# A vision tower on one core: two TensorE steps in halves, and the next image's projections one quad later

### What does this kernel compute?

```python
h = einsum('bnk,ek->bne', patches, W) + b + pos_embed
# attention on layernorm(h): D = 64, 8 heads of 8, a bias per key and head
q, k, v = (xn @ Wq + bq, xn @ Wk + bk, xn @ Wv + bv)      # by head
scores = einsum('bihd,bjhd->bhij', q, k) / sqrt(hd) + col_bias
out = einsum('bhij,bjhd->bihd', softmax(scores), v) @ Wo + bo
h = h + out
# 8 experts, the two best per token, gelu between w1 and w2
h = h + moe(layernorm(h))
```

### Which lines change?

The embedding (8 chunks of the tokens, two matmul passes each) is split into chunks 0 to 3 in quad 1 and 4 to 7 in quad 3; before, all of it was in quad 2. The output projection is split likewise over quads 16 and 18; before, all of it was in quad 18. The two transpositions, the two Q and K projections and the V projection go from quads 7 to 11 to quads 8 to 12; `sq` (norms of Q and K) stays in quad 14 and `flag` in quad 19. TensorE signals a halved step after its last half, and VectorE handles it in the quad of the last half. The evacuations keep their quads. The stage of the experts still runs its output projection whole.

```diff
@@ -46,8 +46,10 @@
 EVAC_SLOTS = {8 * g + 7 + LAG: g for g in range(3)}
 LAST_EVAC_SLOT = LAG - 1
 
-AUX_SLOTS = {2: ["embed"], 7: ["norm_t0"], 8: ["norm_t1"], 9: ["qk0"], 10: ["qk1"], 11: ["v"], 14: ["sq"],
-             18: ["out_proj"], 19: ["flag"], 23: ["post_t"], 25: ["router"], 31: ["combine_t"]}
+AUX_SLOTS = {1: [("embed", 0)], 3: [("embed", 1)], 8: [("norm_t0", 0)], 9: [("norm_t1", 0)], 10: [("qk0", 0)],
+             11: [("qk1", 0)], 12: [("v", 0)], 14: [("sq", 0)], 16: [("out_proj", 0)], 18: [("out_proj", 1)],
+             19: [("flag", 0)], 23: [("post_t", 0)], 25: [("router", 0)], 31: [("combine_t", 0)]}
+HALVED = ["embed", "out_proj"]
 PREP = ["embed", "norm_t0", "norm_t1", "qk0", "qk1", "v", "sq", "flag"]
 POST = ["out_proj", "post_t", "router", "combine_t"]
 ROUTER_EXP_BLOCK = 52
@@ -81,11 +83,15 @@
 
 
 def steps_of(slot, prep, post):
-    return [s for s in AUX_SLOTS.get(slot, []) if (prep and s in PREP) or (post and s in POST)]
+    return [(s, n) for s, n in AUX_SLOTS.get(slot, []) if (prep and s in PREP) or (post and s in POST)]
+
+
+def is_last(step, part):
+    return part == 1 or step not in HALVED
 
 
 def aux_order(prep, post):
-    return [s for slot in range(QUADS) for s in steps_of(slot, prep, post)]
+    return [s for slot in range(QUADS) for s, n in steps_of(slot, prep, post) if is_last(s, n)]
 
 
 
@@ -553,12 +559,14 @@
 
         def tensor_steps(pe):
 
-            def aux_step(step, n, done, drained):
-
-                pe.wait_ge(aux_drained, drained) if not (isinstance(drained, int) and drained == 0) else None
+            def aux_step(step, n, done, drained, part=None):
+
+                chunks = range(NCH) if part is None else range(part * NCH // 2, (part + 1) * NCH // 2)
+                if drained and chunks[0] == 0:
+                    pe.wait_ge(aux_drained, drained)
                 if step == "embed":
                     pe.wait_ge(x_loaded, 16 * (n + 1))
-                    for c in range(NCH):
+                    for c in chunks:
                         last = pe.matmul(aux[:, c * D:(c + 1) * D], xT[:, c * P:(c + 1) * P], w_tok[:, :],
                                          start=True, stop=True)
                 elif step in ("norm_t0", "norm_t1"):
@@ -614,7 +622,8 @@
                         last = pe.transpose(aux.bitcast(BF16)[:, c * P:(c + 1) * P],
                                             comb_parts[:, 2 * c:2 * c + 2, :, :].rearrange("p t a e -> p (t a e)"),
                                             ident_bf[:, :])
-                last.then_inc(aux_filled, 1)
+                if chunks[-1] == NCH - 1:
+                    last.then_inc(aux_filled, 1)
 
             return aux_step
 
@@ -1222,7 +1231,9 @@
                             fallback(b, 0, flag)
                         if slot == 16:
                             fallback(b, 1, flag)
-                        for step in steps_of(slot, not last, not first):
+                        for step, part in steps_of(slot, not last, not first):
+                            if not is_last(step, part):
+                                continue
                             filled = aux_base(b) + order.index(step) + 1
                             if step in PREP:
                                 prep_step(step, b + 1, filled, st)
@@ -1341,9 +1352,10 @@
                             pe.wait_ge(aug_loaded[q // 16], 16 * AUG_DMAS * (b + 1))
                             fallback(b, q // 16, flag)
                         scores(b, q)
-                        for step in steps_of(q, not last, not first):
+                        for step, part in steps_of(q, not last, not first):
                             i = order.index(step)
-                            aux_step(step, b + 1 if step in PREP else b - 1, aux_base(b) + i + 1, aux_base(b) + i)
+                            aux_step(step, b + 1 if step in PREP else b - 1, aux_base(b) + i + 1, aux_base(b) + i,
+                                     part if step in HALVED else None)
                         if q >= LAG:
                             values(b, q - LAG)
                         elif not first:
```

### What does the profiler show before the change?

How to read it: one execution, slowest core, us unless ns; L and a number is a source line. 1 busy time by engine, 2 the same in 40 slices (tenths; PEclk the granted TensorE clock), 3 DMA queues, 4 the chain that set the end, 5 groups by cost and what they waited for, 6 DMA issues and landing times. The chain is left out here.

```text
span 1251.6 us, 23570 instructions
## 1 busy us (share of the span) xinstructions
PE 1148.2 (92%) x8722; PEld 340.5 (27%) x8738; DVE 737.3 (59%) x1953; ACT 1038.0 (83%) x1124; POOL 117.8 (9%) x128
## 2 busy tenths in 40 slices
PE   2269999999999999999999999999999999899998
PEld 2022222222232323232222232222222212323222
DVE  8734365656666666666666666666666633665554
ACT  0059999999999999999999999999999999554553
POOL 4303010101010101000101010101010100000000
PEclk9999999999999999999999999999999999899999
DMA  1133131313131313131313131313131320013221
GB/s 39 52 78 81 37 87 40 88 40 88 40 88 40 88 40 88 40 88 41 88 41 87 40 87 40 88 40 89 40 88 31 88 57 10 25 37 87 72 63 47
DMA packets 61673, 75.96 MB, mean 61 GB/s; under 512 B 25989, under 2 KB 31109, under 8 KB 61533
## 3 DMA queue, kind: packets, MB, share of 16 engines
q1 hardware_dynamic: 59452, 73.78, 23.1%
q10 hardware_dynamic: 1600, 0.27, 0.1%
q0 software_dynamic: 480, 0.06, 0.1%
HBM read 37.47 MB, written 36.49 MB: 59 GB/s over the span
## 5 line engine op out<-in xcount | busy, mean ns | idle before, releaser
L1108 ACT ACTIVATE probs<-psum 128x1024 f32<-128x1024 f32 x1024 | 951.3, 1099 | 47.0 <-PE psum L1291 46.2
L1307 PE MATMUL psum<-probs,VA 128*32 128x512 f32 x4096 | 546.5, 606 | 8.1 <-DVE oT L1176 7.4
L1291 PE MATMUL psum<-QA,KA 54*128 54x512 bf16 x2048 | 349.6, 386 | 33.6 <-ACTq L1127 10.2
L1291 PEld LDWEIGHTS psum<-QA,KA 54*128 54x128 bf16 x2048 | 81.4, 93 | 535.9 <-ACT probs L1108 493.6
L1143 ACT ACTIVATE probs<-psum,b 128x1024 f32<-128x1024 f32 x64 | 71.1, 1114 | 81.4 <-PE psum L1360 75.1
L1307 PEld LDWEIGHTS psum<-probs,VA 128*32 128x32 f32 x4096 | 82.6, 108 | 139.8 <-issue 105.7
L1176 DVE STREAM_TRANSPOSE oT<-psum 128x512 f32<-128x512 f32 x64 | 45.8, 715 | 122.9 <-PE psum L1307 122.2
L1244 DVE TENSOR_TENSOR probs<-probs,psum 128x1024 f32<-128x1024 f32 x64 | 78.1, 1221 | 66.4 <-PE psum L1370 57.7
L1360 PE MATMUL psum<-m_x,w 64*128 64x512 f32 x256 | 73.3, 651 | 1.5 <-ACT probs L1143 1.5
L1384 PE MATMUL psum<-probs,w 128*64 128x512 f32 x256 | 70.0, 626 | 0.4 <-DVE probs L1244 0.4
L1108 ACT ACT_TABLE_LOAD x1 | 1.3, 1283 | 72.2 <-issue 72.2
(11 more groups left out here) (182 smaller groups left out, 906.7 us busy)
## 6 DMA issues: line engine op xcount, KB each, us to landing
QA<-q_parts_d SPq DMA_DIRECT2D x64, 192.0 KB
KA<-k_parts_d SPq DMA_DIRECT2D x64, 192.0 KB
q_parts_d<-qk_parts SPq DMA_DIRECT2D x32, 192.0 KB, 2.5
k_parts_d<-qk_parts SPq DMA_DIRECT2D x32, 192.0 KB, 2.7
xT<-in_xT SPq DMA_DIRECT2D x16, 256.0 KB, 3.5
q_parts_d<-qk_parts SPq DMA_DIRECT2D x32, 128.0 KB, 2.6
k_parts_d<-qk_parts SPq DMA_DIRECT2D x32, 128.0 KB, 2.6
x_d<-x2T SPq DMA_DIRECT2D x16, 256.0 KB, 2.0
```

The costliest lines, as they stand in the source:

```text
L1108: nc.scalar.activation(probs[:, k % PROB_BUFS, :], score_buf(buf_of(k)), ACT.Exp).then_inc(exped, 1)
L1291: last = pe.matmul(score_buf(buf_of(k))[:, (g % 2) * BANK:(g % 2 + 1) * BANK], KA[rows_of(h, SCORE_ROWS), h // 2, jt * P:(jt + 1) * P], QA ...
L1307: last = pe.matmul(o_acc[32 * g:32 * g + 32, :], VA[:, jt, h, :], probs[:, k % PROB_BUFS, (g % 2) * BANK:(g % 2 + 1) * BANK], start=(jt == ...
```

### What were the times without the change?

| what | before |
|---|---|
| median of 3 runs (lowest to highest) | 1252.64 us (1251.94 to 1253.59) |
| profiled execution: its time / its span | 1253.5 us / 1251.6 us |
| TensorE (PE) busy | 1148.2 us, 92% of the span |
| ScalarE (ACT) busy | 1038.0 us, 83% |
| VectorE (DVE) busy | 737.3 us, 59% |
| 1024 exps on ScalarE (line 1108): busy / idle ahead of them | 951.3 us / 47.0 us, 46.2 of it behind TensorE's scores (line 1291) |
| embedding (line 562) / output projection (line 604) on TensorE, 16 images | 33.7 us / 33.2 us |

### Faster or slower?

Run time went up by 0.79%.

The changed kernel takes 1262.62 us (1261.06 to 1263.29), the one before 1252.29 us (1251.81 to 1253.59), each the median of four runs. The ratio is 1.0079 with a 95% interval of 1.0062 to 1.0097: it is slower by some 10.3 us, 0.8%. The profiled executions differ by 8.8 us in span.

The account below looks back on a forecast made before the run. The prediction took ScalarE's exps to set the pace in the attention stage. It added 14 images at +1.0 us, first and last roughly cancelling: 1252.6 + 14 = 1266.6, rounded to 1266 us, range 1257 to 1270.

Parts of the forecast that it names:

- ScalarE's exps set the pace: Attention stage: one exp takes 0.92 us, a quad 1.85 us, with TensorE a little ahead.
- the halves can win only parts of its gaps: ScalarE's gaps, attention stage: no work is removed, so only parts of 1.76 us per image can be won.
- it stands still only behind the embedding and the output projection: ScalarE in the attention stage: stands still 0.78 us after the embedding and 0.98 us after the output projection.
- the chain on VectorE would be as long after the change as before: V projection's end to evacuation's end: 12.91 us before; a V projection 1.85 us later moves the evacuation to about 550.45.
- the values of quad 18 start late whatever the halves save ahead of them: Quad 18: values can't start before 550.5, 1.0 us later than before, whatever the halves save.
- the 1.0 us per image: Values of quad 18, and the next scores after them, come late: +1.0 us for each of 14 images.
- The slack behind the evacuation: Before the change: evacuation from 547.90 to 548.60, covered by the output projection until 549.61; values behind it started at 549.54.
- VectorE work without a break: After the V projection: VectorE works without a break, ends its chain for `sq` and only then transposes, from 547.90.
- the embedding wins about nothing: Quads 1 to 3: TensorE waits about 0.4 us for quad 1's evacuation, so halving the embedding wins about nothing.
- the first and last images cancel: Attention stage: the effects on the first and last images were expected to roughly cancel, adding nothing to the sum.
- 14 x 1.0 us: Whole kernel: +1.0 us for each of the 14 images with both kinds of steps, 14 us added to 1252.6.

### Why the direction was right and the sizes were not

The main cause of the 10.3 us is that the projections moved one quad later take VectorE's chain with them. The evacuation of the value sums in quad 17 stands behind that chain, and the values of quad 18 now wait for it in every image. They start 0.10 us after it ends, where before they started 1.38 us after it in the mean. Two runs show it: with the later projections alone the kernel took 1267.8 us, and with the whole change in place, but the last two instructions of that VectorE chain put off until after the evacuation, it took 1250.5 us; the kernel before took 1253.2 us beside them.

In what follows, "behind" is the time by which ScalarE falls behind its own pace, one exp in 0.917 us, and an image is one of the 14 that have both kinds of steps.

- That ScalarE's exps set the pace, and the halves can win only parts of its gaps, held. With the output projection in halves and nothing else changed, the kernel took 1246.0 us: there ScalarE falls 0.64 us behind per image instead of 1.09 us. That it stands still only behind the embedding and the output projection was not so: behind the Q, K and V projections it falls 1.38 us behind too, but by the same amount in both kernels.
- That the chain on VectorE would be as long after the change as before, held: 12.47 us against 12.43 us in the mean, from the take-over of the V projection to the end of the evacuation.
- That the values of quad 18 start late whatever the halves save ahead of them, held for what lies between the V projection and quad 18. With the output projection in halves ScalarE fell 0.44 us behind in quad 16 and 1.10 us in quad 18, 1.54 us together; with the later projections alone and that step whole it fell 1.57 us behind in quad 18. It did not hold for the embedding, which lies ahead of the V projection: what its halves save, 0.15 us per image, brings the V projection and so the evacuation forward.
- **The step that failed in size is the 1.0 us per image.** It measured 0.44 us. The slack behind the evacuation was read from one image, 0.94 us, and that image has the least slack of the 14: most had 1.28 or 1.50 us, the mean is 1.38 us. Nor did VectorE work without a break: in the image that was read it waited 0.84 us for GpSimd within its chain, in the other images 0.47 or 0.48 us. From the means the sum comes out: the V projection came 1.66 us later within the image, the chain took 0.04 us more, and 1.38 - 0.10 = 1.28 us of slack was there to take it up, which leaves 0.42 us.
- **That the embedding wins about nothing was wrong too**, by a little. TensorE did wait for the evacuation of quad 1, which the embedding in halves no longer covers, for 0.42 us, but over quads 1 to 3 ScalarE fell 0.74 us behind instead of 0.89 us. This is most of why the V projection came less than a full quad later.
- **That the first and last images cancel was wrong.** The last gained 0.45 us, the first lost 2.87 us. The first has no output projection to stand between evacuation and values, so it had no slack before either, and TensorE's wait there grew from 0.47 to 3.30 us. VectorE's chain was longer in it, 13.46 us where it was 12.32 us before, and right behind the wait, where TensorE's granted clock was down to 0.64, ScalarE lost another 1.1 us. So 6.1 + 2.87 - 0.45 = 8.5 us stands where 14 x 1.0 us was forecast. That the time fell into the range of 1257 to 1270 us is partly luck: one step was too large, and another left out a loss.

Between the 8.5 us found in the attention stage and the 10.3 us of the medians 1.8 us are left. The profiled executions differ by 8.8 us, so 0.3 us lie outside that stage. The other 1.5 us come from the choice of executions: the profiled one of the kernel before took 1253.5 us, 1.2 us over its median, and that of the changed kernel 1262.3 us, 0.3 us under its own. What makes executions of one kernel differ so is not shown.

### What carries over to other kernels?

Before a step is moved later, follow the engine that takes over its result up to the next thing queued on it: here a step of TensorE moved by one quad delayed an evacuation that TensorE needs six quads after that step. A long step may be what hides a wait: before halving or moving it, look when that wait ends, and not only how long the step is. And read such a slack over all images: one gave 0.94 us, the mean was 1.38 us.

### What did the runs show of the hardware?

In the first image of the changed kernel the long wait cost more than itself. The timeline of VectorE, TensorE and ScalarE around the end of VectorE's chain, and then the busy times and TensorE's granted clock of the two stretches around it:

```profile
111.58 1.13 DVE L467 CAST shift_parts<-shift_rest 72x512 bf16<-72x512 f32 x1
...
112.75 1.04 DVE L469 TENSOR_TENSOR shift_parts<-shift_rest,shift_parts 72x512 bf16<-72x512 f32 x1
113.72 0.70 DVE L1185 STREAM_TRANSPOSE oT<-psum 128x512 f32<-128x512 f32 x1
...
114.52 1.07 PE L1318 MATMUL psum<-probs,VA 128*32 128x512 f32 x8 [3.30 <-ACT probs L1117]
...
116.60 1.93 PE L1318 MATMUL psum<-probs,VA 128*32 128x512 f32 x8
...
119.07 2.85 ACT L1117 ACTIVATE probs<-psum 128x1024 f32<-128x1024 f32 x3 [0.96 <-PE psum L1302]
```

```profile
core 0: us, PE busy (x) PEld busy (x) DVE busy (x) ACT busy (x) POOL busy (x), PEclk, DMA share, GB/s
112.00:116.00 4.00, 1.48 (x12) 0.32 (x12) 3.05 (x5) 1.52 (x2) 3.36 (x5) 0.93 0.37 120
116.00:120.00 4.00, 4.00 (x26) 0.57 (x22) 0.14 (x1) 2.86 (x4) 3.24 (x8) 0.64 0.94 179
```

TensorE stood still for 3.30 us ahead of 114.52. Its granted clock was 0.93 in the stretch of that wait and 0.64 in the next; the next group of values, at 116.60, took 1.93 us instead of 1.06 us, in line with its lower level of 1.2 GHz in place of 2.4 GHz for part of that stretch. Behind it ScalarE stood still for another 0.96 us, ahead of 119.07. With the last two instructions of VectorE's chain put off until after the evacuation, TensorE stood still for 1.67 us there, the granted clock stays at 1.00 in both stretches, and this second gap is gone. The Trainium skill, "TensorE: Matmul & The Clock Gate", section "Part 1: The HAM clock gate", says that its gate gives the array only these two clocks, the lower one when it has been idle. This trace agrees, with 0.64 of the full clock behind 3.30 us of standing still.

In the same place two VectorE instructions took 1.13 and 1.04 us (lines 467 and 469), where an ordinary image has 0.42 and 0.76 us. GpSimd was filling constants then; the kernel does this in the first image only. The Trainium skill, "SBUF — State Buffer", section "SBUF: two separate sides", says that VectorE and GpSimd share one pair of ports, which one of them holds for a whole instruction while the other waits; on VectorE's side this goes for instructions in a 2-port mode, and for those with two inputs in SBUF against a GpSimd instruction that reads SBUF. The two long instructions are in line with that, but no run here tested it: put off until after the evacuation, the same two took 0.42 and 1.02 us, also while GpSimd was filling constants.

A wait's named releaser can mislead: TensorE's 17.8 us were put down to ScalarE's exps, which had long been done. It was the evacuations of quads 17 and 1: the values that waited started 0.10 us after those ended. With the last two instructions of VectorE's chain put off until after the evacuation of quad 17, the 17.8 us fall to 8.7 us.
